# Experts of a vision tower: stationary weight blocks, an attention that runs ahead, early V and K

**Profiler page.** One profiled execution on the slowest core, in us unless ns is written; L12 is line 12 of the kernel. 1 busy time (PEld: TensorE's weight loads), 2 busy tenths in 40 slices (PEclk: granted clock), 3 DMA queues, 4 the chain that ended last, 5 costly groups with the idle time before them and its releaser, 6 DMA issues.

```text
span 142.6 us, 2665 instructions; the slowest of 8 cores (141.6 to 142.6 us)
## 1 busy us (share of the span) xinstructions
PE 130.6 (92%) x1025; PEld 92.6 (65%) x1025; DVE 75.0 (53%) x210; ACT 44.7 (31%) x119; POOL 29.3 (21%) x47
## 2 busy tenths in 40 slices
PE   7979788999999998899998988899999999999980
PEld 7876567888898866698896644328564764653440
DVE  0003453402554567495827579754279659935513
ACT  3002720645531141211001254346154532811320
POOL 8102200100100001138208100510018015201701
PEclk9999999999999999999999999999999999999999
DMA  3999999999999999999999830100011001000000
GB/s 85 191 292 296 333 313 319 317 347 323 311 322 333 260 237 235 355 405 294 291 335 323 319 145 5 46 16 0 0 33 36 0 21 41 0 5 0 0 0 21
DMA packets 7581, 25.69 MB, mean 180 GB/s; under 512 B 1365, under 2 KB 2601, under 8 KB 6289
## 3 DMA queue, kind: packets, MB, share of 16 engines
q1 hardware_dynamic: 7280, 25.25, 56.6%
q10 hardware_dynamic: 290, 0.28, 0.6%
HBM read 24.79 MB, written 0.07 MB: 174 GB/s over the span
## 4 chain that ended last, share of the span: by engine, by line
PE 63%; DVE 15%; issue 8%; DMA 5%; POOL 4%; ACT 2%; POOLq 0%; SPq 0%; DVEq 0%; ACTq 0%
PE a_bank L535 5%; PE f_bank L687 5%; PE f_bank L535 5%; DMA w<-in_weights 5%; PE f_bank L915 5%; PE f_bank L548 5%; PE f_bank L932 4%; DVE h L1344 3%; POOL rstd L468 2%; PE a_bank L705 2%; PE a_bank L654 2%; PE s_bank L899 2%; PE a_bank L880 2%; DVE stats L1235 2%; PE f_bank L647 2%
## 5 line engine op out<-in xcount | busy, mean ns | idle before, releaser
L468 POOL TENSOR_TENSOR rstd<-var_eps,minus_half 72x1 f32<-72x1 f32 x14 | 8.2, 586 | 101.9 <-DVE var_eps L1237 92.4
L548 PE MATMUL f_bank<-zeros 128*128 128x128 f32 x118 | 16.9, 296 | 1.3 <-DVE zeros L1272 1.1
L548 PEld LDWEIGHTS f_bank<-zeros 128*128 128x128 f32 x118 | 15.7, 207 | 2.5 <-DVE zeros L1272 1.1
L932 PE MATMUL f_bank<-w,hid 128*72 128x256 f32 x64 | 15.5, 382 | 0.0
L535 PE MATMUL a_bank<-w,xt 128*72 128x256 f32 (+1 forms) x36 | 11.0, 428 | 0.5 <-ACT xt L1080 0.5
L915 PE MATMUL f_bank<-w,x 128*72 128x512 f32 x24 | 11.0, 597 | 0.2 <-ACT x L1152 0.2
L932 PEld LDWEIGHTS f_bank<-w,hid 128*72 128x72 f32 x64 | 8.6, 143 | 3.8
L687 PEld LDWEIGHTS f_bank<-xt,w 128*128 128x128 f32 x72 | 9.8, 191 | 1.1
L687 PE MATMUL f_bank<-xt,w 128*128 128x72 f32 x72 | 9.5, 268 | 0.0
L1235 DVE BATCH_NORM_STATS2 stats<-a_bank 72x6 f32<-72x256 f32 x3 | 1.3, 428 | 12.5 <-PE a_bank L654 7.6
L535 PEld LDWEIGHTS a_bank<-w,xt 128*72 128x72 f32 x36 | 4.8, 143 | 3.5 <-issue 1.8
(11 more groups left out here) (249 smaller groups left out, 257.2 us busy)
## 6 DMA issues: line engine op xcount, KB each, us to landing
w<-in_weights SPq DMA_DIRECT2D x10, 1024.0 KB, 25.2
w<-in_weights SPq DMA_DIRECT2D x6, 768.0 KB, 21.5
w<-in_weights SPq DMA_DIRECT2D x8, 512.0 KB, 17.8
w<-in_weights SPq DMA_DIRECT2D x12, 256.0 KB, 17.7
w<-in_residuals SPq DMA_DIRECT2D x5, 288.0 KB
w<-w SPq DMA_DIRECT2D x18, 36.0 KB
scratch<-in_patches ACTq DMA_DIRECT2D x1, 216.0 KB, 4.7
kc<-in_constants SPq DMA_DIRECT2D x1, 211.0 KB, 9.6
```

The lines of the kernel that those rows point to most:

```text
L468: nc.gpsimd.tensor_tensor(rstd[:, n:n + 1], var_eps[:, n:n + 1], minus_half[:], ALU.pow).then_inc(rstd_ready, 1)
L548: nc.tensor.matmul(o[:, 0:P], zeros[:], zeros[:], start=True, stop=True)
L932: product = nc.tensor.matmul(o, hid[:, k], weight(f"e{e}_down", k, D, slice(0, D)), start=k == 0 and not last, stop=k == FB - 1)
```

**Timings so far.**

- median of the runs: 145.24 us
- the profiled execution: its time: 144.72 us
- its span, slowest core: 142.6 us
- spans of the eight cores: 141.6 to 142.6 us
- granted clock of TensorE: 1.00 on all cores
- busy, share of the span: TensorE, its weight loads: 130.6 us (92%), 92.6 us (65%)
- VectorE, ScalarE, GpSimd: 75.0 us (53%), 44.7 us (31%), 29.3 us (21%)
- chain that ended last: TensorE 63%, VectorE 15%, issue 8%, DMA 5%, GpSimd 4%

**Reference program.**

```python
def _encoder_layer(x, iw, ib, ow, ob, l1w, l1b, l2w, l2b, n1w, n1b, n2w, n2b):
    ...
    qkv = x @ iw.T + ib
    q, k, v = jnp.split(qkv, 3, axis=-1)
    ...
    scores = jnp.einsum('bhqd,bhkd->bhqk', q, k) / scale
    attn = jax.nn.softmax(scores, axis=-1)
    o = jnp.einsum('bhqk,bhkd->bhqd', attn, v).transpose(0, 2, 1, 3).reshape(b, s, d)
    o = o @ ow.T + ob
    x = _layernorm(x + o, n1w, n1b)
    ff = jax.nn.relu(x @ l1w.T + l1b) @ l2w.T + l2b
    return _layernorm(x + ff, n2w, n2b)
gate_logits = x.mean(axis=1) @ gate_w.T + gate_b
_, top_idx = jax.lax.top_k(gate_logits, K)
gate_weights = jax.nn.softmax(gate_logits, axis=-1)
mask = jnp.zeros_like(gate_weights).at[jnp.arange(x.shape[0])[:, None], top_idx].set(1.0)
expert_outs = jax.vmap(_encoder_layer, in_axes=(None, 0, ...))(x, ...)
return jnp.einsum('be,ebsd->bsd', gate_weights * mask, expert_outs)
```

**Modification.**

- Feed-forward of an expert: eight up blocks of 128 features, each with a 128x128 block of weights stationary and the 72 tokens moving, so the result comes out transposed; ScalarE does all eight relus, straight from PSUM. `down(e, j)` stands behind `up(e, j + 2)`; the last two of an expert run behind the first up blocks of the next.
- Q and K are projected in the same form, block by block, without a copy and without a transpose. VectorE masks K straight from PSUM; each expert has a place of its own for Q and K.
- V of expert n is projected one iteration earlier, and the copies of the first go out before the last two weight loads.
- The scores and the transposed probabilities of expert e + 2 are made in iteration e; values, output projection and normalisation of expert e + 1 stay there.
- The base of the sum (h plus the gated bias) is added by VectorE, and the last expert's residual by VectorE instead of an identity matmul. The residual row x1_b has two buffers.

```diff
@@ -291,7 +290,8 @@
         res_rows = early_part(5, EXPERTS, D)
         out_b, gain1, bias1, bias2, gain2 = (res_rows[:, i] for i in range(5))
         x_ob = early_part(EXPERTS, D)
-        x1_b = late_part(D)
+        x1_b = [late_part(D) for _ in range(2)]
+        kx.append(late_part(C, HB, T, partitions=P))
         attn_sum = late_part(D)
         ffn_sum = late_part(D)
 
...
-        def qk_banks(e):
-
-            return (f_bank[1], f_bank[0], f_bank[2]) if e == 1 else (a_bank[0], a_bank[1], a_bank[3])
-
-        def up_banks(e):
-
-            if e + 1 < EXPERTS:
-                return f_bank[0:2], (f_bank[2], f_bank[0])
-            return (a_bank[0], a_bank[2]), (f_bank[2], a_bank[1])
+        def k_place(e):
+
+            return [a_bank[3], f_bank[1], f_bank[1], a_bank[3]][e][:, 0:C * T]
+
+        def q_place(e):
+
+            return [a_bank[1], f_bank[2], f_bank[2], a_bank[4]][e][:, 0:C * T]
+
+        def v_place(e):
+            return [a_bank[0], f_bank[0], a_bank[2]][e - 1][0:T, 0:D]
+
+        def up_place(j):
+            return [f_bank[0], f_bank[2]][j % 2][:, 0:T]
+
+        def down_place(e):
+            return (f_bank[1] if e + 1 < EXPERTS else a_bank[2])[0:T, 0:D]
 
         ffn_bank = [f_bank[1], a_bank[0], f_bank[2], f_bank[0]]
 
...
@@ -419,11 +426,23 @@
 
 
         rstd_of_norm = [1, 3, 4, 5, 6]
...
+            def replicate_v(e):
+
+                sp.wait_ge(ev_copied, e)
+                if e > 1:
+                    sp.wait_ge(ev_ready, e)
+                for i in range(IMG):
+                    for s in range(STACK):
+                        sp.dma_start(v_copies[TOK * s:TOK * (s + 1), i], v_tok[toks_of[i]]).then_inc(ev_dma, 16)
 
             names = iter(source)
             for k in range(W1_PARTS):
@@ -445,15 +464,12 @@
                 if name == f"e{EXPERTS - 1}_out":
 
                     sp.wait_ge(sum_full, 4)
+                if name == f"e{EXPERTS - 1}_up":
+                    replicate_v(1)
                 load(name)
 
-            for e in range(1, EXPERTS):
-
-                sp.wait_ge(ev_copied, e)
-                sp.wait_ge(ev_ready, e)
-                for i in range(IMG):
-                    for s in range(STACK):
-                        sp.dma_start(v_copies[TOK * s:TOK * (s + 1), i], v_tok[toks_of[i]]).then_inc(ev_dma, 16)
+            for e in range(2, EXPERTS):
+                replicate_v(e)
             sp.wait_ge(acc_ready, EXPERTS)
             sp.dma_start(out, acc[:]).then_inc(out_dma, 16)
...
+            for e in range(EXPERTS - 2):
+
                 root(1)
+                root()
+                residual1(e + 2)
+                gain2_gate(e + 2)
+            root(1)
+            root(1)
 
...
+            def project_k(e, c):
+
                 wait_weight(f"e{e}_qkv")
-                project(qk_banks(e)[0][0:T, :], xt, f"e{e}_qkv", 3 * D, slice(0, 2 * D)).then_inc(eqk_full, 1)
+                if e == 2:
+                    pe.wait_ge(k_ready, C * e)
+                if e == 3:
+                    pe.wait_ge(scores_in, e)
+                for k in range(C):
+                    last = nc.tensor.matmul(k_place(e)[:, T * c:T * (c + 1)],
+                                            weight(f"e{e}_qkv", k, 3 * D, slice(D + P * c, D + P * (c + 1))), xt[:, k],
+                                            start=k == 0, stop=k == C - 1)
+                if c == C - 1:
+                    last.then_inc(ek_full, 1)
...
             def project_v(e):
 
-                project(a_bank[2][0:T, 0:D], xt, f"e{e}_qkv", 3 * D, slice(2 * D, 3 * D)).then_inc(ev_full, 1)
-
-            def transpose_qk(e):
-                pe.wait_ge(eqk_copied, e + 1)
-                _, q_t, k_t = qk_banks(e)
-                transpose_tokens(k_t, qk[:, D:]).then_inc(eqk_t_full, 1)
-                transpose_tokens(q_t, qk).then_inc(eqk_t_full, 1)
+                if e == 2:
+                    pe.wait_ge(gate_in, 1)
+                if e == 3:
+                    pe.wait_ge(o_ready, IMG * 2)
+                wait_weight(f"e{e}_qkv")
+                project(v_place(e), xt, f"e{e}_qkv", 3 * D, slice(2 * D, 3 * D)).then_inc(ev_full, 1)
 
             def scores(e):
 
@@ -844,8 +895,7 @@
                     pe.wait_ge(pads_zero, 2)
                 else:
 
-                    pe.wait_ge(attn_taken, e)
-
+                    pe.wait_ge(scores_in, e)
                 pe.wait_ge(k_ready, C * (e + 1))
                 for c in range(C):
                     pe.wait_ge(q_ready, C * e + c + 1)
...
             def transpose_probs(e):
                 pe.wait_ge(exp_ready, e + 1)
+                if e == 0:
+
+                    pe.wait_ge(ev_copied, 1)
+                else:
+
+                    pe.wait_ge(attn_taken, e)
+                    pe.wait_ge(o_t_ready, C * e)
                 for g, n in enumerate(STACKS):
                     o = a_bank[g // 4][0:n * TOK, PADDED * (g % 4):PADDED * (g % 4 + 1)]
...
             def transpose_out(e):
                 pe.wait_ge(o_ready, IMG * (e + 1))
                 for c in range(C):
-                    last = nc.tensor.transpose(a_bank[3][:, PADDED * c:PADDED * (c + 1)], on[:, P * c:P * (c + 1)],
+                    last = nc.tensor.transpose(a_bank[1][:, PADDED * c:PADDED * (c + 1)], on[:, P * c:P * (c + 1)],
                                                ident(slice(0, PADDED), PADDED))
                 last.then_inc(o_t_full, 1)
 
             def project_out(e):
                 wait_weight(f"e{e}_out")
-                o, last = a_bank[4][0:T, 0:D], e == EXPERTS - 1
-                if last:
-
-                    nc.tensor.matmul(o, ident(tokens, T), x_ob[:, e], start=True, stop=False)
+                o = a_bank[0][0:T, 0:D]
                 for k in range(C):
                     pe.wait_ge(o_t_ready, C * e + k + 1)
                     product = nc.tensor.matmul(o, ot[:, k], weight(f"e{e}_out", k, D, slice(0, D)),
-                                               start=k == 0 and not last, stop=k == C - 1)
+                                               start=k == 0, stop=k == C - 1)
                 product.then_inc(attn_full, 1)
 
             def transpose_z1(e):
+
+                if e + 1 < EXPERTS:
+                    pe.wait_ge(p_t_ready, 2 * (e + 1) + 1)
                 pe.wait_ge(z1_ready, e + 1)
-                transpose_tokens(f_bank[2], z).then_inc(z1_t_full, 1)
-
-            def up(e, b, first=0, stop=C):
+                transpose_tokens(a_bank[0], z).then_inc(z1_t_full, 1)
+
+            def up(e, j):
 
                 wait_weight(f"e{e}_up")
-                if b and 0 < e < EXPERTS - 1:
+                if FB * e + j >= 2:
+
+                    pe.wait_ge(relu_ready, FB * e + j - 1)
+                elif j == 0:
+                    pe.wait_ge(ev_copied, 2)
+                else:
+
+                    pe.wait_ge(q_ready, C * 3)
+                for k in range(C):
+                    pe.wait_ge(x1_ready, C * e + k + 1)
+                    product = nc.tensor.matmul(up_place(j), weight(f"e{e}_up", k, FF, slice(P * j, P * (j + 1))), x1[:, k],
+                                               start=k == 0, stop=k == C - 1)
+                product.then_inc(eup_full, 1)
+
+            def down(e, j):
+
+                wait_weight(f"e{e}_down")
+                o, last = down_place(e), e == EXPERTS - 1
+                if j == 0 and last:
+
+                    pe.wait_ge(o_ready, IMG * EXPERTS)
+                    pe.wait_ge(x1_b_ready, EXPERTS)
+                    nc.tensor.matmul(o, ident(tokens, T), x1_b[e % 2], start=True, stop=False)
+                elif j == 0 and e:
 
                     pe.wait_ge(ffn_taken, e)
-                for k in range(first, stop):
-                    pe.wait_ge(x1_ready, C * e + k + 1)
-                    product = nc.tensor.matmul(up_banks(e)[0][b][0:T, :], x1[:, k],
-                                               weight(f"e{e}_up", k, FF, slice(BANK * b, BANK * (b + 1))),
-                                               start=k == 0, stop=k == C - 1)
-                if stop == C:
-                    product.then_inc(eup_full, 1)
-
-            def transpose_up(e, b):
-                pe.wait_ge(eup_copied, 2 * e + b + 1)
-                transpose_tokens(up_banks(e)[1][b], ut[:, BANK * b:], FB // 2).then_inc(eup_t_full, 1)
-
-            def down(e, first, stop):
-
-                wait_weight(f"e{e}_down")
-                o, last = f_bank[1][0:T, 0:D], e == EXPERTS - 1
-                for k in range(first, stop):
-
-                    pe.wait_ge([relu_dve, relu_act][k // (FB // 2)], FB // 2 * e + k % (FB // 2) + 1)
-                    product = nc.tensor.matmul(o, hid[:, k], weight(f"e{e}_down", k, D, slice(0, D)),
-                                               start=k == 0 and not last, stop=k == FB - 1)
-                if stop == FB:
+                pe.wait_ge(relu_ready, FB * e + j + 1)
```

(328 more changed lines are left out.)

94 lines of the change are left out of this document (37 added, 57 removed).

**Forecast.** From about 76 us on, TensorE was taken to bound the four experts. The terms 4 + 0.9 + 0.9 + 1.75 less 0.75 were given as about -7 us: 138.0 us, between 135.3 and 141.5 us.

**Outcome.** Change in run time: -4.7%.

The changed kernel takes 138.12 us (median of 4 runs, 138.10 to 138.22), 0.953 of the time before, 95% interval 0.9511 to 0.9549. Every ratio here is taken against executions of the kernel before that were made beside those of the variant (median 144.85 us beside the experiments) and leaves out executions in which one die was slow, so it can differ a little from the ratio of the medians printed. The profiled execution has a span of 135.9 us on its slowest core, 6.7 us less than the 142.6 us before, at a granted clock of 1.00.

A forecast was written before the change was run, and what follows sets the result against it.

The forecast's parts named there:

- Feed-forward: Up and down products of the four experts: eight groups at 6.7 us for 7.69 us, 1.0 us saved per expert, 4 us in all.
- its twin in the first layer: First layer's four stationary-block matmuls (72 columns moving) alternating with two down matmuls: a group starts 0.84 us after the last.
- The old form was priced: Old feed-forward per expert: 3.58 us up matmuls, 0.64 us transposes, 3.47 us for 16 down matmuls, 7.69 us together.
- Q and K: Experts' attention: 1.72 us plus about 0.3 us of transposes become 1.8 us; 0.2 us less per expert, 0.9 us in all.
- The two identity matmuls: Those of h and the last expert's residual go, two instructions each at 0.217 us: 0.9 us saved.
- Waits: About 1.5 to 2 us of the first stretch's 1.9 us idle TensorE back; 0.5 to 1 us subtracted for new waits, above all at affine1.
- The tail after the last matmul: End of the kernel: some 4 us after the last matmul were to stay.
- The reason given for the first stretch: K skips a copy and transpose before masking; with projections of experts 1 and 2 as filler, 1.5 to 2 us back.
- later attention chains fit into a turn of about 10 us: Experts' turns: softmax, values and norm fit in about 10 us, VectorE needing about 9 us; 0.5 to 1 us subtracted for new waits.
- The strongest way to the other side: VectorE's stricter order or late V copies hold TensorE back some 2.5 us each turn: 147 us; no separate chance given.
- about 9 us had been forecast: VectorE's work in an expert's turn of about 10 us, having lost the relus: about 9 us.

**Why the prediction was right.**

The forecast was 138.0 us; the kernel took 138.12 us for 145.24 us before. The main cause of the gain: TensorE bounds the four experts, and the change takes 5.5 us of instructions and 1.2 us of waiting out of its 61.9 us there. Half of it is the feed-forward, 3.4 us. With its old form put back in the otherwise changed kernel the time was 141.71 us, 3.6 us of the 7 us lost again. The shorter work became time in full only because the attention was spread over two turns: with the same products, and the attention of each expert back in one turn of the loop, the kernel took 141.56 us, 3.4 us more. The two figures are no terms of one sum: the first is work put back, the second waiting that comes back when the shorter turns no longer hide the attention. The form of Q and K, the identity matmuls and the early V were not run alone; their shares are read from the account of TensorE's time.

That the forecast lies within 0.1 us is partly luck. Its terms add up to 6.8 us, which gives 138.4 us, and it was rounded to 138.0; the terms were off by up to 1 us to both sides, and measured they add up to 6.7 us.

Step by step:

- **Feed-forward, forecast -4 us: measured -3.44 us on TensorE.** The up products with their transposes fell from 16.84 to 13.62 us, the down products from 14.77 to 14.55 us. The form was priced by its twin in the first layer, 0.84 us for an up block and a down product; the steady pairs do take 0.83 us (0.40 and 0.43). Over the whole the pair came to 0.88 us (28.17 us for 32), which is 1.5 us more than steady pairs would need. Some 0.8 us of it lie in blocks that do not stand behind a down product (0.49 us for the first of a turn, behind 24 small matmuls, and 0.51 us behind the scores, up to the next start), and 0.7 us in four pairs of down matmuls in front of an instruction of another kind. The old form was priced a little low too, 30.8 us for the 31.6 us of the account.
- **What the alternation gives: 0.9 us.** With the same blocks in rows of eight (two groups of four, with the scores between them where there are any) and the down products in a row, the kernel took 138.97 us. Up blocks cost 1.13 us more, idle time grew by 0.43 us, and down products cost 0.64 us less, nearly all of it in three pairs that stood in front of an instruction of another kind and ended later for it (0.53 to 0.72 us); a steady pair takes 0.43 to 0.44 us in either order. Without alternation the up blocks (14.75 us) are dearer than the old up products were (13.98 us); what the form saves by itself is the transposes, 2.86 us. Behind a down product the second matmul of a block starts 0.062 us after the first and the others 0.111 us apart, 0.100 us each on average; in a row of blocks all start 0.111 to 0.112 us apart, and 0.113 to 0.120 us with the ends of the row counted. An estimate from the 0.215 us that 256 moving columns take gives 0.060 us for 72. That fits a bound by the load of the 128-column block, one load in four being hidden behind the long product, so that the first matmul costs only its 72 columns. It is an inference: no run varied the columns of the block. The Trainium skill, page "TensorE: Matmul & The Clock Gate", section "LDWEIGHTS (loading the stationary operand)", lets a load grow with the columns of the stationary operand and gives columns / 1.2 in ns, 107 ns for 128. By that rule, the float32 blocks agree (0.111 us a matmul), while the transposes of the kernel before do not (0.062 to 0.067 us with the same 128 columns).
- **Q and K, forecast -0.9 us: measured -0.79 us** (8.29 to 7.50 us).
- **The two identity matmuls, forecast -0.9 us: measured -1.16 us** (0.59 and 0.57 us, where 0.43 us each had been priced).
- **Waits, forecast 1.5 to 2 us back in the first stretch and 0.5 to 1 us of new ones in the turns: this step missed in both halves, and the misses cancel.** Up to the first up product idle time fell from 1.60 to 0.63 us, about 1 us; and the turns have no new waits, 0.16 us for 0.38 before. The net is 1.19 us for a forecast of 1.0; that this term fits is luck. The tail after the last matmul stays at 4.0 to 4.1 us, as forecast.
- **The reason given for the first stretch, that K no longer passes through a copy and a transpose before it is masked, did not carry to its end.** K of expert 0 is masked 1 us earlier (77.62 us for 78.58), and yet z of expert 0 is transposed at 91.11 us for 91.19. The timelines of TensorE show the lead shrinking, to 0.5 us at the scores of expert 0 and 0.24 us at its values. Before:

```profile
80.12 0.72 PE L855 MATMUL s_bank<-scratch,qt 64*64 64x144 f32 x16
...
84.63 0.67 PE L880 MATMUL a_bank<-scratch 108*36 108x48 f32 x24 [0.51 <-ACT scratch L1135]
```

  After:

```profile
79.60 0.72 PE L905 MATMUL s_bank<-scratch,qt 64*64 64x144 f32 x16
...
84.39 0.67 PE L937 MATMUL a_bank<-scratch 108*36 108x48 f32 x24
```

  The timeline of VectorE in the changed kernel shows what takes the rest (L1499 masks K of expert 1, L1520 normalises the output of expert 0, L1508 shifts the scores of expert 1, L1491 masks V of expert 1, L1528 begins the norm of expert 0):

```profile
84.47 0.93 DVE L1499 SCALAR_TENSOR_TENSOR scratch<-f_bank,bias,kc 128x288 f32<-128x288 f32 x2
85.33 0.86 DVE L1520 TENSOR_TENSOR on<-a_bank,ex_sum 36x256 f32<-36x256 f32 x2
...
87.35 0.76 DVE L1508 TENSOR_TENSOR scratch<-s_bank,mx 100x576 f32<-100x576 f32 x1
88.02 0.68 DVE L1491 TENSOR_TENSOR scratch<-w,kc 108x512 f32<-108x512 f32 x1
88.62 0.41 DVE L1528 TENSOR_TENSOR w<-a_bank,w 72x256 f32<-72x256 f32 x1
```

  The values of expert 0 are there at 85.06 us and wait for the mask of K of expert 1 until 85.33. Masking V of expert 1 ahead of the norm costs little: the output projection that the norm needs ends on TensorE at 88.52 us, 0.1 us before the norm begins. What the first stretch gained shows up as work done by its end, the V projection of expert 2 and the probabilities of expert 1.
- **That later attention chains fit into a turn of about 10 us held only by the new order, which the forecast had not credited.** Spread over two turns, the chain leaves TensorE without a gap (10.10 us busy of 10.10 in the second turn). Brought back into one, it makes the turns 11.6 us long, with 0.78 us of waiting for each norm, in place of 10.1 and 8.9 us; the durations of its links add up to only about 10.6 us, an estimate from the changed kernel's timeline. The old turns of 12.5 and 11.5 us were long enough to hide most of such a chain. Of the 7 us, 3.4 hang on this; the forecast priced it at nothing.
- **The strongest way to the other side**, VectorE or late V copies holding TensorE up by 2.5 us a turn, did not come about: no idle time ahead of a turn's values is shown, and VectorE has 7.32 us of work in a turn of 10.1 us, where about 9 us had been forecast.

**What to carry to other kernels.**

Account for the bounding engine start to start, by instruction, in the stage where the change acts; a form that already runs elsewhere in the same kernel gives its price within 5% (0.84 us forecast, 0.88 us measured a pair); what is missing lies at the seams, where a group stands behind small matmuls or in front of an instruction of another kind. When the work of a turn is cut, compare what is left with the length of the dependent chain that the turn hides: here the chain needs 11.6 us, and cutting the turn from 12.5 to 10 us paid in full only with the chain spread over two. With few columns moving, look at the price of the stationary block: behind a long product a matmul with a 128-column block costs 0.100 us on average, in a row of its own kind 0.113 to 0.120 us, and the long product gets no dearer. Before an instruction on a busy engine is moved to start a chain earlier, follow the lead link by link: here 1 us at the first link was 0.1 us at the last.

**What the runs showed of the hardware that was not expected.**

- **Behind two gaps of 1.8 us together, the clock cost 4 us more.** This is the kernel in which each expert's attention is back in one turn and the probabilities of expert 1 are moved out of the first stretch as well. On its slowest core TensorE was busy for 1.77 of 3 us from 88 to 91 us, waited 1.23 and then 0.59 us, and had a granted clock of 0.71, 0.50 and 0.50 in the next three stretches of 3 us, 0.50 being the lower of its two levels, 1.2 GHz. Full clock came back between 100 and 103 us; another wait of 1.05 us lay in between. The kernel took 147.78 us. From the start of the stage to the last down product such cores needed 64.6 to 64.9 us and the one that kept its clock 60.8 us. With the filler left in place (2.49 of 3 us busy there), all clocks of the profiled execution were 0.998 or more, and it took 141.56 us. The Trainium skill, page "TensorE: Matmul & The Clock Gate", section "What's actually happening", says that the gate follows how busy the array has recently been, between 1.2 and 2.4 GHz; by that rule, the trace agrees on the seven cores whose clock fell.
- **The same program and the same gap did not lower the clock on every core.** Both gaps have the same length on all eight cores. Core 4 had 1.17 of 3 us busy in the window that holds them and kept 1.00, with a span of 140.2 us; core 3 had 1.18 of 3 us busy there and fell. Core 3 from 88 us on:

```profile
88.00:91.00 3.00, 1.18 (x7) 0.54 (x5) 2.24 (x8) 1.24 (x5) 1.42 (x3) 1.00 0.91 280
91.00:94.00 3.00, 2.99 (x21) 2.88 (x22) 0.74 (x2) 1.73 (x6) 0.57 (x1) 0.77 0.26 86
94.00:97.00 3.00, 1.95 (x30) 1.69 (x30) 1.29 (x4) 0.41 (x2) 0.00 (x0) 0.50 0.08 25
```

  Over the six executions of that kernel between one and four of the eight cores stayed at 1.00 (spans of 140.1 to 141.8 us), and not the same ones each time. What decides it is left open. In that order the filler in the first stretch is thus worth more than its idle time; how the changed kernel would do without it was not run.
- **Transposes do not pay the price of a 128-column block.** In the kernel before, eight of them, with 128 stationary columns and 72 moving, start 0.061 to 0.067 us apart, and its chain of waits has

```profile
97.06 0.51 PE f_bank L542 x8
```

  for them, 0.064 us each, where an up block's matmul of the same stationary and moving columns takes 0.100 to 0.120 us. The load time of columns / 1.2 that the Trainium skill gives in the section on LDWEIGHTS of its page "TensorE: Matmul & The Clock Gate" holds for the matmuls here and not for these transposes.
